# Neighbour maximum of a graph network: the fifteen sure gathers of a tile each behind a gate of TensorE

**Profile.** One profiled execution on the slowest core, in us unless ns is written; L12 is line 12 of the kernel. 1 busy time (PEld: TensorE's weight loads), 2 busy tenths in 40 slices (PEclk: granted clock), 3 DMA queues, 4 the chain that ended last, 5 costly groups with the idle time before them and its releaser, 6 DMA issues. The chain is left out here.

```text
span 5956.6 us, 92454 instructions
## 1 busy us (share of the span) xinstructions
PE 5087.9 (85%) x24260; PEld 2362.8 (40%) x24370; DVE 4805.1 (81%) x8597; ACT 1963.3 (33%) x2560; POOL 1216.6 (20%) x1398
## 2 busy tenths in 40 slices
PE   2778887877773599999999999689999988999997
PEld 2344444444431333333333333334444444444443
DVE  4899998999886288888888888788888867887877
ACT  2555665655551445444444444000000000000000
POOL 2666666666661000000000000000000000000000
PEclk8999999999997699999999999789999988999998
DMA  6889999898882111111111110031212102222211
GB/s 207 237 221 245 248 230 246 237 239 238 220 206 41 58 40 40 37 44 36 43 38 39 42 37 15 1 113 64 78 64 76 59 1 106 71 71 71 71 64 29
DMA packets 115765, 628.48 MB, mean 106 GB/s; under 512 B 26288, under 2 KB 34928, under 8 KB 55840
## 3 DMA queue, kind: packets, MB, share of 16 engines
q1 hardware_dynamic: 78224, 482.61, 22.8%
q0 software_dynamic: 34768, 73.21, 11.2%
q10 hardware_dynamic: 2304, 67.11, 2.6%
HBM read 551.49 MB, written 75.53 MB: 105 GB/s over the span
## 5 line engine op out<-in xcount | busy, mean ns | idle before, releaser
L1157 PE MATMUL bank<-w,GX 128*128 128x512 f32 x6144 | 2830.6, 607 | 27.4 <-DVE w L1342 17.5
L1354 DVE SCALAR_TENSOR_TENSOR w<-q,E,m 128x512 f32<-128x512 f32 x2048 | 1454.2, 748 | 303.1 <-PE bank L1157 185.8
L1157 PEld LDWEIGHTS bank<-w,GX 128*128 128x128 f32 x6144 | 1127.5, 191 | 1394.0 <-issue 1385.9
L275 POOL DMA_INDIRECT ring<-x_ext,idx x1051 | 1049.0, 998 | 684.9 <-issue 449.1
L398 PE MATMUL sums<-lone,xs 128*128 128x512 fp8e4 x3072 | 776.2, 390 | 258.3 <-DVE top L487 235.1
L1342 DVE SCALAR_TENSOR_TENSOR w<-q,E,u 128x512 f32<-128x512 f32 x1024 | 762.5, 746 | 176.6 <-PE bank L1157 175.6
L1331 DVE SCALAR_TENSOR_TENSOR u<-theta,E,m 128x512 fp8e4<-128x512 f32 x1024 | 766.7, 750 | 139.9 <-ACT theta L1224 132.8
L1213 ACT ACTIVATE above<-bank,offset 128x512 fp8e4<-128x512 f32 x1024 | 647.6, 683 | 631.1 <-PE bank L1087 629.0
L331 ACT ACTIVATE stage<-tp 128x1024 fp8e4<-128x1024 uint16 x512 | 523.0, 1023 | 650.9 <-PE tp L370 645.5
L487 DVE TENSOR_TENSOR top<-top,sums 128x1024 f32<-128x1024 f32 x496 | 602.3, 1214 | 114.9 <-PE sums L398 113.3
L398 PEld LDWEIGHTS sums<-lone,xs 128*128 128x128 bf16 x3072 | 276.5, 99 | 742.3 <-issue 466.3
(11 more groups left out here) (226 smaller groups left out, 3358.6 us busy)
## 6 DMA issues: line engine op xcount, KB each, us to landing
adjb<-in_adj SPq DMA_DIRECT2D x256, 1024.0 KB
m<-mask_t SPq DMA_DIRECT2D x192, 1024.0 KB, 4.9
mask_t<-stage ACTq DMA_DIRECT2D x16, 4096.0 KB, 19.1
ring<-x_ext,idx POOLq DMA_INDIRECT x1051
out<-X SPq DMA_DIRECT2D x1, 4096.0 KB, 15.9
nhc<-nhd POOLq DMA_DIRECT2D x32, 2.0 KB, 3.3
Wn<-in_L_gnn_W SPq DMA_DIRECT2D x3, 64.0 KB, 1.8
A<-in_L_gnn_a SPq DMA_DIRECT2D x6, 0.5 KB, 2.1
```

The costliest lines, as they stand in the source:

```text
L275: pool.indirect_dma_start(ring[:, s, :], None, x_ext, bass.IndirectOffsetOnAxis(ap=idx[:, k, s:s + 1], axis=0)).then_inc(done, 16)
L1157: last = nc.tensor.matmul(acc[b][:, :], GX[:, j, :], w[:, j % WR, :], start=(j == 0), stop=(j == T - 1))
L1354: nc.vector.scalar_tensor_tensor(out=w[:, j % WR, :], in0=q, scalar=E[:, j:j + 1], in1=m[:, b, j, :], op0=ALU.max, op1=ALU.mult).then_inc( ...
```

**Old kernel.**

- median of three runs: 5956.82 us
- profiled execution: 5958.15 us, span 5956.6 us
- TensorE busy: 5087.9 us (85%)
- VectorE busy: 4805.1 us (81%)
- ScalarE busy: 1963.3 us (33%)
- GpSimd busy: 1216.6 us (20%)
- indirect gathers of L275: 1051, 1049.0 us busy
- queue of the gathers: 34768 packets, 73.21 MB, 11.2% of the 16 DMA engines' span
- read and written: 105 GB/s over the span

**Computes.**

```python
# adj: 8192 x 8192 int32 of zeros and ones, symmetric, ones on the diagonal
def _L0_gnn_ref(X, adj):
    mask = adj != 0
    def body(_, mrows):
        vals = jnp.max(jnp.where(mrows[:, :, None], X[None, :, :], neg), axis=1)
        has_nbr = jnp.any(mrows, axis=1)
        return (None, jnp.where(has_nbr[:, None], vals, jnp.zeros((), X.dtype)))
    _, out = lax.scan(body, None, mask.reshape(n // CHUNK, CHUNK, n))
    return out.reshape(n, f)

x = _layernorm(x + _L0_gnn_ref(x, adj), axis=-1)
# then three times: x = _layernorm(x + gat(x, W, a, adj), axis=-1)
```

**Patch.** GpSimd's `tile` issues each of the fifteen sure gathers by itself. Ahead of gather number `part` (0 to 14) of tile t it waits for a count of TensorE: for an even part that part/2 steps of transposes of phase t+2 are done, for an odd one that the sum of pairs of step (part-1)/2 of phase t+2 is done. `report` comes after the fifth gather and not after the sixth. The first two and the last two tiles are written out of the loop and have no such waits.

```diff
--- before.py
+++ after.py
@@ -31,6 +31,7 @@
 FIRST = [sum(SIZES[:g]) for g in range(GROUPS)]
 SURE = 2
 HALF = SLOTS // 2
+LATER = 2
 SRT = (SLOTS + 7) // 8 * 8
 CI = 512
 NC = N // CI
@@ -281,16 +282,29 @@
                 blanks.wait(0)
                 pool.sem_inc(rest_ready, 1)
 
-            def tile(t, k):
+            def tile(t, k, paced=True):
+
+                def follow(part):
+                    if paced and part % 2 == 0:
+                        hold(pool, transposed, t * 8 + LATER * 8 + part // 2)
+                    elif paced:
+                        hold(pool, sums_ready, t * 8 + part // 2 + 1 - LATER * 8)
 
                 hold(pool, idx_ready, t + 1)
                 hold(pool, upper_free, t + 1)
-                gather(k, HALF // 2, HALF // 2, gathered)
-                report()
+                for i in range(HALF // 2):
+                    follow(i)
+                    gather(k, HALF // 2 + i, 1, gathered)
+                    if i == HALF // 2 - 2:
+                        report()
                 hold(pool, lower_free, t + 1)
-                gather(k, 0, HALF // 2, gathered)
+                for i in range(HALF // 2):
+                    follow(HALF // 2 + i)
+                    gather(k, i, 1, gathered)
                 hold(pool, rest_free, t + 1)
-                gather(k, FIRST[1], SIZES[1], low_in)
+                for i in range(SIZES[1]):
+                    follow(HALF + i)
+                    gather(k, FIRST[1] + i, 1, low_in)
                 pool.reg_add(extra.reg, extra.reg, 16 * SIZES[1])
                 hold(pool, need_in, t + 1)
                 for g in range(SURE, GROUPS):
@@ -303,9 +317,13 @@
                         nc.gpsimd.memset(ring[:, FIRST[g]:FIRST[g] + SIZES[g], :], -BIG).then_inc(blanked, 1)
                         pool.reg_add(blanks.reg, blanks.reg, 1)
 
-            with pool.Fori(0, T // 2) as it:
+            tile(0, 0, False)
+            tile(1, 1, False)
+            with pool.Fori(1, T // 2 - 1) as it:
                 tile(it * 2, 0)
                 tile(it * 2 + 1, 1)
+            tile(T - 2, 0, False)
+            tile(T - 1, 1, False)
             report()
             pool.wait_ge(missed_ready, 1)
             nc.gpsimd.partition_all_reduce(missed_all[:, :], missed[:, :], P, bass.bass_isa.ReduceOp.max).then_inc(missed_shared, 1)
```

**Predicted.** The prediction took VectorE to set the pace in the neighbour maximum, with the DMA close behind. Zero for the later last gathers and 12 us saved on waits gave 5956.8 - 12 = 5945 us, range 5885 to 5985 us.

**After the run.** About level: a run takes 0.25% more time than it did.

The changed kernel takes 5973.38 us, the median of 42 runs (5964.32 to 5986.21); beside it the kernel before took 5958.82 us (42 runs, 5941.2 to 5975.59). The ratio is 1.0025, with a 95% interval of 1.0019 to 1.0031: slower by about 15 us. The profiled execution of the changed kernel took 5975.9 us with a span of 5974.3 us, 17.7 us longer than the span before.

A forecast was written before the change was run, and what follows sets the result against it.

The forecast's parts named there:

- The size of the slip: Neighbour maximum, ordinary tile: the gates make the last gathers start about 0.5 to 1 us later.
- on the path this is zero: Neighbour maximum: later last gathers cost 0 us, hidden by GpSimd's 3.7 us wait per tile for the upper ring.
- The 12 us gain: Neighbour maximum: 12 us saved, set between zero and about 26 us if a third of 41.6 us of waits is saved.
- 24.4 us in 8 waits of TensorE: In 900 us of the neighbour maximum, TensorE stands still for the adjacency, longest 9.3 us; the gates might shorten this.
- the second sum: VectorE's waits for gathered rows to land, 17.2 us in 900 us of the neighbour maximum, thought partly saveable.
- act only there: Neighbour maximum: gates bind only where TensorE stands still for the adjacency, 24.4 us in 8 waits in 900 us.
- The way to the other side: Tiles with two or more optional gathers: 1 us slip reaches landings VectorE awaits, some 60 tiles, 60 us slower, 6017 us.

**Why the prediction was wrong.**

The prediction said 5945 us, 12 us faster; measured were 14.6 us more than before (5973.38 against 5958.82 us, ratio 1.0025, 1.0019 to 1.0031).

**The main cause.** The gates let the last gathers of a tile start about 1.3 us later. In one tile of four ScalarE issues a 4 MB store at that moment. Where such a tile has optional gathers, the last of them now starts mostly 2.8 instead of 0.7 to 1.5 us behind the store. In six of these tiles it lands 17.0 to 22.5 us behind the store instead of 12.1 to 16.6 us, and in the one that was looked at closely VectorE wants it 17.2 us behind the store. So the next phase has to wait: seven such phases took 233.9 us instead of 212.7 us. An eighth got 6.8 us longer too, but the phase ahead of it got 8.4 us shorter, so it is not counted here. Six tiles like them without optional gathers, five of which land by 10.9 us behind the store, took 163.8 us both times.

Two experiments place the loss. Gates on only the last three sure gathers of only these tiles cost the whole of it (5966.9 against 5948.21 us), and gates on only the tile behind them did not (ratio 1.001, 0.9998 to 1.0021). With the store moved three steps later the gates cost 1.4 us.

**What was right.** The size of the slip was nearly right: forecast as 0.5 to 1 us, it was 0.9 to 1.2 us on average for the twelfth gather outside the phases after a store, and 1.0 to 1.4 us by the medians for the fifteenth. The wait instructions are free, as the prediction took for granted: with gates that never bind the ratio was 1.0003 (0.9991 to 1.0015).

**The step that failed** is "on the path this is zero", the term of the sum for the slip of the last gathers; the runs show about 15 us in its place. It was read from one ordinary tile, in which GpSimd has 3.7 us to spare before it starts the next tile. But GpSimd's slack is not what the last gathers have: what counts is when they land, and a 4 MB store issued beside them decides that. The prediction never looked at the tile in which the store is issued.

**The 12 us gain** failed as well, and its source was misread. The prediction took 24.4 us in 8 waits of TensorE for a wait for the adjacency that the gates would shorten. All eight end about 0.1 us after an operation of VectorE that comes once in four tiles, 2.15 us each but for one of 9.34 us in which VectorE waited 6.49 us for gathered rows; the second sum, VectorE's 17.2 us of waits for landings, holds that wait already. After the change the eight waits are 16.1 us together, and with the gates taken away they are 16.6 us, so the gates have not shortened them. Nor do the gates act only there, as the prediction had it: in the same 900 us GpSimd waited for them 153 times. The 40 phases that do not follow a store are 10.1 us shorter after the change (1039.3 against 1049.4 us), but 8.4 us of that is the phase ahead of that eighth one, and the kernels whose gates are taken away or never bind show 1040.5 and 1037.6 us. No run shows that the gates have won anything; the kernel before was not profiled beside those two.

**The way to the other side** that the prediction named, optional gathers behind a late fifteenth whose landing VectorE waits for, is the mechanism that was found. It was priced at 1 us in each of 60 tiles, 60 us, and is 21.2 us in seven phases of the profile, because only beside the store does the slip reach a landing that is waited for. The measured time lay inside the stated range of 5885 to 5985 us, but on the other side of the time before than was forecast.

**What to carry to other kernels.**

A transfer's slack is the time between its landing and the moment at which its data are wanted, not the idle time of the engine that issues it; before a transfer is moved by even 1 us, look for the large transfer that is issued next to it, in the one tile of several where that happens. An ordinary tile of a loop tells nothing of the tile with the periodic work. A wait whose cause the profile doesn't name has to be traced before it is counted as a gain: look at what ended just before it did. When phases are compared one by one, look at the neighbour too, for a wait can move over the border between them. And when a phase gets longer, test the gates of the phase ahead of it too: here the profile pointed to the waits of one tile, and those of the tile before it made the loss.

**What the runs showed of the hardware.**

A small transfer beside a large one lands late out of proportion. In one tile, without gates, a 64 KB gather that started 1.48 us behind the 4 MB store landed 16.7 us behind it. With gates on the last three sure gathers of such tiles, the same gather started 2.79 us behind the store and landed 20.9 us behind it, so that 1.3 us cost 4.2 us. In five tiles without optional gathers the last gather went from 1.0 to 1.8 us ahead of the store to 0.3 us behind it, and its landing from 3.6 to 7.5 us behind the store to 9.5 to 10.9 us. The store itself takes 19.1 us to land by the median before the change, 20.0 us after.

In the Trainium skill, "DMA: Bandwidth & Descriptors", section "Queues, rings and completion order", each DMA engine goes round between the queues packet by packet. The tile shown before the change agrees with such sharing, for its last gather landed 14.0 us behind the store's start and the store only 21.7 us. After the change the same gather landed at 21.5 and the store at 21.8 us, so there the trace can't tell sharing from standing behind the store. No run here shows the order of packets within an engine.

Some of VectorE's operations on 24 elements at the end of a tile last until GpSimd's memset of the ring is over. In one tile before the change three of them take 1.06, 0.99 and 0.93 us beside a memset of 0.91 us, and end within 0.1 us of its end:

```profile
769.87 1.06 DVE L619 TENSOR_SCALAR pad<-srt 128x24 f32<-128x24 f32 x1
769.95 0.99 DVE L620 TENSOR_SCALAR bit<-srt 128x24 int32<-128x24 int32 x1
769.98 0.91 POOL L303 MEMSET ring<- 128x256 f32 x2
770.03 0.93 DVE L621 TENSOR_SCALAR base<-srt 128x24 int32<-128x24 int32 x1
```

and in the same tile after the change, where the memset starts 1.2 us later in its phase, the first of them takes 0.19 us and the write of the indices is the one that is long:

```profile
775.64 0.19 DVE L637 TENSOR_SCALAR pad<-srt 128x24 f32<-128x24 f32 x1
...
776.74 1.28 DVE L647 TENSOR_SCALAR idx<-pad 128x24 uint32<-128x24 f32 x1
777.08 0.90 POOL L317 MEMSET ring<- 128x256 f32 x2
```

The Trainium skill, "SBUF — State Buffer", section "SBUF: two separate sides", calls the port pair that the two engines share an exclusive lock, which VectorE needs in some modes and with some operands only, and under which the loser is blocked for the whole instruction. The durations agree with such blocking; in which mode these operations ran the trace does not show, nor who held the lock first, for the recorded start of each long one shown lies within 0.4 us of the memset's, most of them ahead of it. The collisions moved with the memset from one operation to another, and no run isolates what they are worth.
